# Graph kernel: order of ScalarE's, VectorE's and GpSimd's work within a row block, and hinted loop branches

## What was changed

In step 0 GpSimd computes the level (`guess`) before it adds the first half of the columns. ScalarE puts two of the four sums between the weight copies, and in step 1 does its exponentials after the first copies. VectorE reads the adjacency result of f-1 at the end of round f in step 1, no longer in round f+1. TensorE's logits are placed behind the first turn, and in step 1 those of f+2 two parts of the adjacency later. The branch past both repairs is one in step 0. Every `Fori` of the five engines, those of the projections included, becomes a `loop()` with `hint_back_edge=True`.

```diff
+        def loop(eng, first, end):
+            return nc.Fori(first, end, engines=bass.OrderedEngineSet([eng.engine]), hint_back_edge=True)
...
-                with pe.Fori(2, HALF - 1) as j:
+                with loop(pe, 2, HALF - 1) as j:
...
             def first_step(f, odd):
+                guess(0, f, odd)
                 add_columns(f, 1, 2 * f + 2)
-                guess(0, f, odd)
                 add_columns(f + 1, 0, 2 * f + 3)
...
-            def take_weights(s, i, between=lambda g: None, ahead=lambda g: None):
+            def take_weights(s, i, between=lambda g: None):
...
+                wait(act, attn_ready, s * T + i)
                 for g in range(0, WG, 2):
-                    ahead(g // 2)
-                    if g == 0:
-                        wait(act, attn_ready, s * T + i)
...
                     def between(k):
                         if s == 0 and new and k in (1, 3):
                             split_hi(0, f + 1, k // 2)
-                    def ahead(k):
+                        if s == 0 and new and k in (0, 2):
+                            sum_above(s, nxt, k // 2)
                         if s == 1 and new:
-                            for n in ((0, 1), (2,), (3,), ())[k]:
+                            if k == 0:
+                                exponentials(s, f + 1, nxt)
+                            for n in ((0,), (1, 2), (3,), ())[k]:
                                 last = sum_above(s, nxt, n)
                                 if n == K - 1:
                                     last.then_inc(sums_ready, 1)
-                    if new:
+                    if new and s == 0:
                         exponentials(s, f + 1, nxt)
                     if old:
-                        take_weights(s, f - 1, between, ahead)
+                        take_weights(s, f - 1, between)
...
                     if s == 0 and new:
-                        for k in range(K):
+                        for k in range(2, K):
                             last = sum_above(s, nxt, k)
...
-                with v.If(worst > 8191):
-                    exact_path(e, win, target[:, odd:odd + 1])
-                    if s == 1:
-                        keep_last_equals(e, win)
-                if s == 0:
-                    with v.If(worst > 0):
-                        keep_last_equals(e, win)
+                with v.If(worst > (0 if s == 0 else 8191)):
+                    if s == 0:
+                        with v.If(worst > 8191):
+                            exact_path(e, win, target[:, odd:odd + 1])
+                    else:
+                        exact_path(e, win, target[:, odd:odd + 1])
+                    keep_last_equals(e, win)
...
                         if taken > 1:
-                            take_s(1, f - 2)
                             take_attention(1, f - 2)
                         find_threshold(1, f, odd)
                         keep(1, odd)
                         settle(1, f, odd)
+                        if taken > 0:
+                            take_s(1, f - 1)
...
                     def between():
                         part = next(parts)
+                        if part[0] == 0 and new > 0 and s == 1:
+                            logits(s, f + 1, range(3, NLC))
                         adjacency(s, summed, kts=part)
-                        if part[0] == 0 and new > 1:
+                        if part[0] == (0 if s == 0 else 7) and new > 1:
                             logits(s, f + 2, range(3))
...
-                    if new > 0:
+                    if new > 0 and (s == 0 or ready == 0):
                         logits(s, f + 1, range(3, NLC))
```

More of the change, by code:

```diff
@@ L341, in _ @@
                 step0(i)
-            with sp.Fori(3, T - 1) as i:
+            with loop(sp, 3, T - 1) as i:
                 step0(i, i - 3)
@@ L406, in _ @@
             step1(3)
-            with sp.Fori(4, T) as f:
+            with loop(sp, 4, T) as f:
                 step1(f)
@@ L448, in _ @@
                 layer(1)
-                with sp.Fori(1, HALF - 1) as j:
+                with loop(sp, 1, HALF - 1) as j:
                     layer(2 * j, (0, j))
@@ L591, in _ @@
             add_columns(0, 0, 1)
-            with pool.Fori(0, HALF - 1) as j:
+            with loop(pool, 0, HALF - 1) as j:
                 first_step(2 * j, 0)
@@ L597, in _ @@
             add_columns(T - 1, 1, 2 * T)
-            with pool.Fori(0, HALF) as j:
+            with loop(pool, 0, HALF) as j:
                 second_step(2 * j, 0)
@@ L668, in take_xt @@
                     act.wait_ge(wq_split, 1)
-                with act.Fori(0, HALF) as j:
+                with loop(act, 0, HALF) as j:
                     for b in range(2):
@@ L729, in ahead @@
                                     last.then_inc(sums_ready, 1)
-                    if new:
+                    if new and s == 0:
                         exponentials(s, f + 1, nxt)
                     if old:
-                        take_weights(s, f - 1, between, ahead)
+                        take_weights(s, f - 1, between)
                     else:
                         for k in range(4):
-                            ahead(k)
                             between(k)
                     if s == 0 and new:
-                        for k in range(K):
+                        for k in range(2, K):
                             last = sum_above(s, nxt, k)
@@ L756, in _ @@
                 frame(1, 1)
-                with act.Fori(1, HALF - 1) as j:
+                with loop(act, 1, HALF - 1) as j:
                     frame(2 * j, 0)
@@ L794, in _ @@
                 layer(3)
-                with act.Fori(2, HALF) as j:
+                with loop(act, 2, HALF) as j:
                     layer(2 * j, (0, j))
@@ L879, in apply @@
             def apply(dst, src):
-                with v.Fori(0, T) as t:
+                with loop(v, 0, T) as t:
                     ts(dst[:, t, :], src[:, t, :], mean[:, t, 0:1], rstd[:, bass.ds(t, 1)], ALU.subtract, ALU.mult)
@@ L905, in projections @@
                     v.wait_ge(pt_made, T)
-                with v.Fori(0, HALF) as j:
+                with loop(v, 0, HALF) as j:
                     for b in range(2):
@@ L970, in exact_path @@
                 v.drain()
-                with v.Fori(0, EXACT):
+                with loop(v, 0, EXACT):
                     v.tensor_tensor(mid, lf[:, 0:1], hf[:, 0:1], ALU.add)
@@ L1260, in _ @@
                     frame(f, f % 2, taken=f)
-                with v.Fori(2, HALF - 1) as j:
+                with loop(v, 2, HALF - 1) as j:
                     frame(2 * j, 0, taken=3)
@@ L1273, in _ @@
                     take_z(T - 3, ys[1][:, T - 3 - HALF, :])
-                    take_s(1, T - 2)
                     take_attention(1, T - 2)
@@ L1398, in _ @@
                 layer(1)
-                with v.Fori(1, HALF) as j:
+                with loop(v, 1, HALF) as j:
                     layer(2 * j, (0, j))
@@ L1442, in projections @@
                 middle = (HALF + 1) // 2
-                with pe.Fori(1, middle) as j:
+                with loop(pe, 1, middle) as j:
                     for b in range(2):
@@ L1447, in projections @@
                     pe.wait_ge(m0_in[1], 32)
-                with pe.Fori(middle, HALF) as j:
+                with loop(pe, middle, HALF) as j:
                     for b in range(2):
@@ L1678, in _ @@
                 adjacency(pass_no, 3)
-                with pe.Fori(2, HALF) as j:
+                with loop(pe, 2, HALF) as j:
                     for odd in range(2):
```

## The computation

```python
# layer 0: graph layer with nucleus attention, two steps
S = adj + I;  Rf = S / S.sum(1, keepdims=True);  Rb = S / S.sum(0)[:, None]
Xf = Xb = Xa = X;  Z = 0
for s in range(2):
    logits = (Xa @ W1) @ W2 @ (Xa @ W3).T
    # per row: keep the largest softmax values until their sum reaches 0.9, softmax again
    idx = argsort(-logits); csum = cumsum(softmax(sorted logits))
    k_i = sum(csum < 0.9) + 1
    A = softmax(where(rank < k_i, logits, -inf))
    Xf, Xb, Xa = Rf @ Xf, Rb @ Xb, A @ Xa
    Z = Z + Xf @ U1[s] + Xb @ U2[s] + Xa @ U3[s]
layer0 = layernorm(X + Z) * gamma + beta
# layer 1: mask = adj > 0; head = mask / norm of its row
#          inc = adj + head; (inc @ h) / inc.sum(-1)
# layer 2: adj @ (h * W)
# layer 3: (D^-1/2 adj.T D^-1/2) @ (h @ weight) + bias
```

## The kernel as it stood

| What | Value |
|---|---|
| median of three | 3337.24 us (3335.78 to 3338.04) |
| profiled execution | 3337.68 us, span 3335.6 us |
| mean granted TensorE clock | 0.925 |
| TensorE matmul busy | 2708.0 us (81%) |
| VectorE busy | 2375.8 us (71%) |
| ScalarE busy | 1879.7 us (56%) |
| GpSimd busy | 567.8 us (17%) |
| chain that ended last | issue 41%, PE 28%, POOLq 12%, DVE 9% |

### Profiler output for the unedited kernel

One profiled execution on the slowest core, in us unless ns is written; L12 is line 12 of the kernel. 1 busy time (PEld: TensorE's weight loads), 2 busy tenths in 40 slices (PEclk: granted clock), 3 DMA queues, 4 the chain that ended last, 5 costly groups with the idle time before them and its releaser, 6 DMA issues.

```text
span 3335.6 us, 60625 instructions
## 1 busy us (share of the span) xinstructions
PE 2708.0 (81%) x19762; PEld 1972.0 (59%) x19762; DVE 2375.8 (71%) x5883; ACT 1879.7 (56%) x1852; POOL 567.8 (17%) x1211
## 2 busy tenths in 40 slices
PE   0757777777777627898898888999869999999899
PEld 0345555556556404555555555555558887888788
DVE  4477777677777568777778877777867776677555
ACT  1567677667767367777777777777232222333333
POOL 0132332233233012122222211222000000000000
PEclk9979899889899768999999999999989999999999
DMA  4123222322232201222222222222613333554565
GB/s 150 41 84 116 98 85 90 111 97 85 85 116 77 84 7 45 75 68 72 66 73 76 66 76 67 75 71 75 199 61 115 121 119 116 163 165 163 172 212 169
DMA packets 205208, 334.39 MB, mean 100 GB/s; under 512 B 93664, under 2 KB 151776, under 8 KB 205024
## 3 DMA queue, kind: packets, MB, share of 16 engines
q1 hardware_dynamic: 205024, 332.51, 30.7%
HBM read 240.84 MB, written 60.95 MB: 90 GB/s over the span
## 4 chain that ended last, share of the span: by engine, by line
issue 41%; PE 28%; POOLq 12%; DVE 9%; DVEq 4%; POOL 3%; ACT 1%; DMA 1%; SPq 1%; ACTq 0%
PE acc L1574 4%; PE acc L1575 4%; PE acc L1576 4%; PE acc_z L1574 3%; PE acc_z L1576 3%; PE acc_z L1575 3%; DVEq L1120 2%; POOLq L528 2%; POOL wide L507 2%; DVE cand L1034 2%; POOLq L517 1%; DVE pb L1028 1%; PE acc_p L1579 1%; PE acc_p L1580 1%; PE acc L1579 1%
## 5 line engine op out<-in xcount | busy, mean ns | idle before, releaser
L650 ACT ACTIVATE pt<-acc 128x512 f16<-128x512 f32 (+1 forms) x416 | 225.8, 543 | 331.7 <-PE acc L1503 204.0
L1574 PE MATMUL acc<-m0h,a_h 128*128 128x257 f16 (+1 forms) x1352 | 372.4, 275 | 34.6 <-issue 28.3
L1526 PE MATMUL acc_p<-m0h,pt 128*128 128x257 f16 x1352 | 378.8, 280 | 0.5 <-ACTq L662 0.5
L1574 PE MATMUL acc<-wide,a_h 128*128 128x512 f16 (+1 forms) x1014 | 369.6, 364 | 8.2 <-DVE wide L1370 8.2
L1528 PE MATMUL acc_p<-m0h,pt 128*128 128x257 f16 x1352 | 376.2, 278 | 0.0
L1527 PE MATMUL acc_p<-m0l,pt 128*128 128x256 f16 x1352 | 374.6, 277 | 0.0
L1576 PE MATMUL acc<-m0h,a_l 128*128 128x257 f16 (+1 forms) x1352 | 370.7, 274 | 0.0
L1575 PE MATMUL acc<-m0l,a_h 128*128 128x256 f16 x1352 | 369.7, 273 | 0.0
L1575 PE MATMUL acc<-wide,a_h 128*128 128x512 f16 (+1 forms) x1014 | 368.8, 364 | 0.0
L1576 PE MATMUL acc<-wide,a_l 128*128 128x512 f16 (+1 forms) x1014 | 366.3, 361 | 0.0
L696 ACT ACTIVATE dump<-e,minus_one 128x3327 f16<-128x3327 f32 x104 | 319.1, 3068 | 5.8 <-issue 1.9
(11 more groups left out here) (333 smaller groups left out, 6791.3 us busy)
## 6 DMA issues: line engine op xcount, KB each, us to landing
a<-adj_t SPq DMA_DIRECT2D x104, 832.0 KB, 4.5
pt<-adj_t SPq DMA_DIRECT2D x52, 832.0 KB, 4.5
da_h<-a_h SPq DMA_DIRECT2D x52, 416.0 KB, 2.6
da_l<-a_l SPq DMA_DIRECT2D x52, 416.0 KB, 3.4
a_h<-da_h SPq DMA_DIRECT2D x52, 416.0 KB, 3.3
a_l<-da_l SPq DMA_DIRECT2D x52, 416.0 KB, 3.9
a<-adj_n SPq DMA_DIRECT2D x26, 832.0 KB, 4.6
pt<-adj_n SPq DMA_DIRECT2D x26, 832.0 KB, 4.7
```

Source lines behind the costliest of these rows:

```text
L650: act.activation(pt[:, half, 4 * g:4 * g + blocks(g), :].rearrange("p t c -> p (t c)"), wt[g % 2][:, 0:w], ACT.Copy, scale=SCALE_P).then_i ...
L1526: mm(acc_p[:, 0:D + 1], ph, m0h[:, kt, 0:D + 1], start=kt == 0, stop=False)
L1574: mm(acc[:, 0:width], wh, mh, start=(pass_no > 1 and kt == 0), stop=False)
```

## On the chip

The kernel now needs 2.5% less time.

The changed kernel takes 3255.72 us (3249.27 to 3258.55, four runs) against 3337.43 us: ratio 0.9753, 95% interval 0.9736 to 0.977. It is 82 us faster; 147 were forecast.

The account below looks back on a forecast made before the run. It took a ring of engines to bound step 0, nearly full VectorE step 1, and TensorE the passes. Gains of 68 + 36 + 78 + 14 = 196 us, three quarters counted (147), gave 3190 us, 3115 to 3262 8 times in 10.

Parts of the forecast that it names:

- The hint in step 0: Announcing the loop's jump back in step 0 was to save about 3 us at each of 12 jumps, 36 us.
- The level ahead of the column sum in step 0: In step 0, GpSimd computing the level first was to end the scan's 2.64 us late start: 26 x 2.6 = 68 us.
- the way to the other side: Slower case, chance 0.05: column sum delays VectorE 3 us, ScalarE's sums delay TensorE 2 us a round, hint idle; 3406 us.
- ScalarE's sums between the copies: Feared loss in both steps: ScalarE's sums between copies hold up TensorE's turning by 2 us a round, 52 x 2.
- Step 1: VectorE's holes of 5.05 and 3.89 us were to shrink by earlier read, copies first and hint: 12 x (3.5 + 3) = 78.
- The three passes: Last passes, bound by TensorE: of its 28.3 us issue idle before their first matmul, half may go, 14 us.
- The allowance: Whole kernel: something else will bind (late sums or attention, little TensorE slack, sagging clock), so three quarters of 196 us count.

## Looking back

### Why the prediction was right in direction and too high in gain

The forecast was 3190 us (3115 to 3262); 3255.72 lies in the range, near its slow end. Of the 147 us counted on, 82 came. The main cause of the gain is the hint at the loops' back edges: alone it took the kernel before from 3338.95 to 3301.41 us (37.5 us), and the changed kernel without it takes 3310.81 us, so that 55 of the 82 us hang on it. The reorderings without the hint gave 27 us. They gained little because each removed one wait and brought another.

**The hint in step 0: right.** It was put at 36 us, 3 for each of 12 jumps. Added alone to the kernel before, it shortened step 0 by 42.2 us; taken alone from the changed kernel, it cost 40.7 us there. VectorE's stand at the jump fell from 50.3 to 3.1 us in 12 jumps. The Trainium skill, page "Runtime: NRT & Kernel Launch", section "Instruction fetch mechanics", says that a taken branch to a target outside the fetched window has to fetch it first; the stands of 4 us at VectorE's jumps, which vanish when the jump is announced, agree with that. No trace here shows the fetch itself.

**The level ahead of the column sum in step 0: the step that failed.** It was priced at 68 us, on the assumption that the column sum beside the scan costs nothing; that it does was named only as the way to the other side. It does: GpSimd's sum of two tensors and VectorE's scan hardly run at the same time. In one round the sum ran from 576.70 to 580.40 us and the scan from 576.76 to 583.88: it ended 3.48 us after the sum, where it takes 3.68 us alone. Over 25 scans (79.7 and 67.9 us busy, less 25 x 3.685) that is 55.5 us more than they take alone, against a wait for the level that shrank from 88.5 to 17.2 us. With GpSimd's old order put back alone the kernel took 3261.13 us, 5 us more, with overlapping intervals: a gain here isn't shown. With the column sum moved behind the scan the scans were quick, but the next operation with two inputs took some 3.15 us instead of 0.14 in each of 25 rounds, and the kernel took 3265.07 us. The Trainium skill, page "SBUF — State Buffer", says in its table of terms that the two engines share a pair of ports that one holds for a whole instruction while the other fully blocks; both stands agree.

**ScalarE's sums between the copies: the wait came, its cost isn't shown.** The way to the other side had TensorE held up for ScalarE's copies by 2 us a round in both steps. TensorE's stand for them did grow, from 23.0 to 119.3 us in step 0 (3.9 us a round) and from 23.7 to 74.8 us in step 1 (2.0 a round). But in step 0 its other stands shrank by more: all that are listed fell from 223.5 to 168.3 us.

**Step 1: the waits named went, others came.** It was priced at 78 us; step 1 gained 22.1. The earlier read of the adjacency result did end TensorE's stand for it (88.6 us to none in the list), and VectorE's wait for logits fell from 56.1 to 3.7 us. But the read has a stand of its own: VectorE stood 37.6 us ahead of reading results, where it had stood 8.6. And the prediction's word that ScalarE's work is only moved, as it has room, was false of its order. With copies ahead of exponentials and the fourth sum behind the third pair of copies, the last sum ends late, GpSimd needs some 8 us for the start value, and ScalarE has next to nothing left to fill them. This ring of ScalarE and GpSimd set the round at 43.3 us, and VectorE waited 80.2 us for the level, where it had waited 15.4, all of it before the first scan. Moving the fourth sum ahead of the third pair of copies, and nothing else, took 46 us off (3209.44 us); step 1 is then 69.0 us shorter than before the change, near the 78 that were priced. Putting ScalarE's whole order in step 1 back also brought the level in time, but TensorE then stood 9.1 us a round for the copies, and the kernel took 3353.42 us: the copies are needed early, and the late fourth sum is the loss. The hint was put at about half of the 78 us. Alone it gave 2.4 us in step 1, as the stand at the jump turned into a wait for logits (56.1 us of such waits before, 81.5 with the hint), and 16 us on top of the reordering.

**The three passes: misread.** 14 us were counted from 28.3 us of TensorE's idle time by "issue". The list of waits of the last stage, before the change, shows it as one stand, not as the sum of many jumps:

```profile
PE acc L1574 <- issue: 28.3, 1, 28.3
```

It is the same after, and the stretch from the last scan to the end gained 0.9 us.

**The allowance.** A quarter was taken off for something else that would bind; the loss was larger. Of the 196 us listed, 104 were for step 0 (62.6 came), 78 for step 1 (22.1), 14 for the passes (0.9). Some 6 us were lost ahead of the first scan and between the steps. TensorE's granted clock, named among the losses, rose instead (0.925 to 0.947 over the kernel).

Left open: what each other part gave in step 0. With the hint in both, the other reorderings without GpSimd's new order shortened step 0 by 12.2 us (858.4 to 846.2), and all of them by 20.4 (to 838.0); without the hint all of them gave 21.9. These are single traces. ScalarE's interleaved sums, TensorE's later logits and the single branch were not taken apart.

### What to carry to other kernels

Before an operation of GpSimd is moved, look at what VectorE runs at its new place: here a GpSimd sum and a VectorE operation with two tensor inputs hardly overlapped, and an operation of 0.14 us paid 3 us, nearly a whole sum. When a reordering removes a wait, follow the round once more through every engine that is "only moved": if one stands for another's answer, keep work back to fill that stand. A group's idle time needs its count beside it before it is multiplied by a number of jumps.

### What the runs showed that was not expected

An operation on one element per partition took 3.16 us beside GpSimd's column sums, against 0.14 us alone, while thirteen maxima over one tensor kept their 4.34 us. The stand can fall on either engine: with the hints left out, a scan that began 0.10 us before GpSimd's sum took its usual 3.68 us, and GpSimd's two sums took 10.84 us, against 7.41 in another run.

A jump back whose stand had cost VectorE 4.2 us (50.3 us in 12) cost it 0.3 us (3.1 in 12) with the hint, and the last passes gained nothing from it (1001.4 us with the hints, 1001.2 without, from the last scan to the end).

The hint is not free for a short loop. A loop of VectorE ahead of the steps, 26 turns of one operation of 0.41 us, took 13.77 us before the change and 13.78 in the changed kernel without hints, from its first operation to the one behind it, and 15.65 us in the changed kernel. In all runs with hints the first scan began at 174.0 to 175.1 us, in the two kernels without at 170.7 and 170.0. A run that hints only the loops of long rounds was not made.
